# First product and gelus of the feed-forward ahead of the block's sums, GpSimd's scatter and store ahead of the slot gathers

## The chip, the cores and the metric

The kernel runs on one core of a Trainium2 chip. The metric is the device time of one execution in microseconds (us). Engines in the profile: PE (matmuls; PEld is its weight load), DVE (VectorE), ACT (ScalarE), POOL (GpSimd) and SP (SyncE, which only starts transfers).

## What is computed

A graph with 6250 nodes of width 256 and 100000 edges goes through two transformer layers (8 heads, feed-forward of width 1024) and one layer with typed relations (4 heads). Everything is float32. Cut to what matters:

```python
for l in range(2):
    xn = layernorm(h)
    q, k, v = xn @ wq[l], xn @ wk[l], xn @ wv[l]        # + biases
    scores = (q[dst] * k[src]).sum(per head) * scale
    attn = softmax of scores over the edges of each dst # each node also has an edge to itself
    agg = segment_sum(attn * v[src], dst)               # 0 where a node has no edge
    h = h + agg @ wo[l] + bo[l]
    h = h + gelu(layernorm(h) @ w1[l] + b1[l]) @ w2[l] + b2[l]
# third layer: the same attention, with a relation vector added to k by edge type, no feed-forward,
# then a layernorm; the result is added to x
```

## The kernel before, in words

A first stage sorts the nodes by their number of edges, in descending order, and puts them into 49 blocks of 128 nodes, one node per partition. Each edge of a node is a slot. Slots are worked on in chunks of four (CH = 4) and rounds of up to six chunks (CPS = 6, 24 slots); a block has `earlier` full rounds and a last round of `filled` chunks. As the blocks are sorted, the first two need two rounds, then come blocks of six, five, four and three chunks, and the last has two.

Each of the three layers runs over the 49 blocks. Every engine has its own loop with the order of its work written out by hand, and engines wait for each other by semaphores. An iteration b works on several blocks at once, each at another stage:

- GpSimd, per block b: `gather_nodes(b)` (an indirect transfer with the node's own rows), then four indirect gathers (L1208) per chunk, which fetch the key and value rows of 128 edges each, then `scatter(b - 5)` (SCATTER_LAG = 5): an indirect scatter of the next layer's keys and values (L1164) and, in the first two layers, a store of the block's record (L1178). A chunk's gathers wait for "used" (PE is done with the buffer's earlier chunk) and "taken" (VectorE has begun with the same chunk of the round before). The scatter waits for "recq" of its block (ScalarE has copied the record out, L1625 and L1626), and for the scatter and the store before it.
- VectorE: `start(b)`, then per chunk a product (L1275) and head sums (L1280). After chunk index 2 it does `finish(b-1)` (L1390, "agg"), which waits for "summed", the end of PE's sums of block b-1. Then the maxima, `second(b-2)` (L1426 or L1430), which waits for the feed-forward's second product "f2", `residual(b-1)`, scales, and a weighing pass over the chunks (L1353).
- ScalarE: exponentials, `normed1(b-1)` (L1595, writes xna), `normed2(b-2)`, `record(b-3)`, `feed_forward(b-1)` (L1583: copies the turned xna to xnaT, semaphore "xTs1"), and `hidden` (L1590): eight gelus per block, which wait for "f1" of PE's first product.
- PE: `turn_sums` (transpose of agg), `project_sums`, the next layer's projections, `turn_hidden(b-1)` (transpose of xna), `turn_normed(b-2)`, and `sums(b)`: a first matmul of the scaled accumulator (L1676), then one matmul per slot with the identity (L1682), accumulated in PSUM, and a closing one (L1685) that raises "summed". `feed_forward` (L1733) is the feed-forward's first product, `feed_out` (L1746) its second.

In the order before, PE begins iteration b with `feed_forward(b-2)`, then `turn_sums(b-1)`, then `feed_out(b-2)`. ScalarE begins iteration b with `hidden(b-2)`. So block b-2's hidden layer is computed after the sums of block b-1:

```python
if exists(b - 2) and not typed:
    feed_forward(b - 2)
if exists(b - 1):
    turn_sums(b - 1)
if exists(b - 2) and not typed:
    feed_out(b - 2)
...
if exists(b):
    sums(k, chunk0, filled)
```

Of the kernel before, what the change touches and what calls it, by code (L numbers as in the profile page):

```python
# [50 lines left out]
SCATTER_LAG = 5  # L51
# [50 lines left out]
def build(nc, x, src, dst, edge_type_64, w, out):  # L102

    with ExitStack() as ctx:
# [320 lines left out]
        def behind(b, lag):  # L425
            return nc.s_assert_within(b - lag, 0, NB - 1 - lag, skip_runtime_bounds_check_because="runs only where b is at least the lag")
# [7 lines left out]
        def exists(b):  # L434
            return not isinstance(b, int) or 0 <= b < NB
# [619 lines left out]
        for l in range(3):  # L1055
# [46 lines left out]
            with nc.Block() as block:  # L1102
# [51 lines left out]
                def _(pool):  # L1154
# [3 lines left out]
                    def scatter(b):  # L1158
                        def do(u):
                            if typed:  # L1160
                                to, of = out, rec_out[:, u, 0:D]
                            else:
                                to, of = kv_dram[l + 1], rec_out[:, u, AT_K:AT_K + 2 * D]
                            pool.indirect_dma_start(  # L1164
                                to, bass.IndirectOffsetOnAxis(ap=scatter_to[:, u:u + 1], axis=0), of, None,
                                bounds_check=N - 1, oob_is_err=False).then_inc(s["scat"], 16)
                        recorded.wait()
                        settle(pool)
                        with pool.If(b >= 1) if not isinstance(b, int) else nullcontext():
                            scattered.wait()  # L1170
                            settle(pool)
                        pick(pool, b % OUT_RING, do, range(OUT_RING))
                        if typed:
                            return
                        with pool.If(b >= 1) if not isinstance(b, int) else nullcontext():
                            stored.wait()
                            settle(pool)
                        pool.dma_start(rec_dram[l + 1][one(b)].rearrange("a p n -> p (a n)"),  # L1178
                                       flat(rec_out[:, one(b % OUT_RING), kept:kept + 4 * D])).then_inc(s["recst"], 16)
# [42 lines left out]
                    with pool.Fori(0, NB) as b:  # L1222
                        counts = blocks.next(b)
                        if not typed:
                            gather_nodes(b)

                        last, _, earlier, rounds_before = counts
                        with pool.Fori(0, earlier + 1) as j:
                            k = round_number(rounds_before + j)
                            chunks_left = pool.snap((earlier - j) * CPS + last, min_val=1, max_val=KMAX * CPS)  # L1230
                            pool.wait_ge(s["idx"], 16 * (k + 1))
                            settle(pool)
                            pick(pool, k % 2, lambda u: gather_round(u, k, chunks_left))
                            pool.nop()
                        with pool.If(b >= SCATTER_LAG):
                            scatter(behind(b, SCATTER_LAG))
                            pool.nop()
                    for b in range(NB - SCATTER_LAG, NB):
                        scatter(b)
# [270 lines left out]
                def _(act):  # L1510
# [76 lines left out]
                    def hidden(b):  # L1587
                        for f in range(KF):
                            act.wait_ge(s["f1"], b * 2 + f // 4 + 1)
                            nc.scalar.activation(gT[:, f, :], ps_big[:, f // 4, (f % 4) * P:(f % 4 + 1) * P], ACT.Gelu,  # L1590
                                                 bias=b_1[:, l, f:f + 1]).then_inc(s["g"], 1)
# [18 lines left out]
                    def turn_normed(b):  # L1610
                        act.wait_ge(s["xT2"], b + 1)
                        for c in range(KD):
                            if l == 0:
                                ins = nc.scalar.activation(xnbT[:, c, :], ps_t2[:, c, :], ACT.Identity,
                                                           scale=ln1[:, 1, 0, c:c + 1], bias=ln1[:, 1, 1, c:c + 1])
                            else:
                                ins = nc.scalar.activation(xnbT[:, c, :], ps_t2[:, c, :], ACT.Identity,
                                                           bias=query[:, c:c + 1])
                        ins.then_inc(s["xTs2"], 1)
# [6 lines left out]
                        nc.scalar.copy(flat(to[:, :, 2 * D:3 * D]), ps_w[:, 0:D]).then_inc(s["recq"], 1)  # L1626

                    def iteration(b):
                        if exists(b - 2) and not typed:
                            hidden(b - 2)  # L1630
                        if exists(b):
                            counts = blocks.next(b)
                            k, chunk0, filled = last_round(counts)
                            start(b, counts[3])
# [3 lines that stand above are left out]
                            def whole(k, chunk0, filled):  # L1638
                                if typed:
                                    relation_rows(next_round(k))  # L1640
                                exp_round(k)
                                sum_out(k)
                            earlier_rounds(act, counts, whole)
                            if typed and not last_block(b):
                                relation_rows(next_round(k))
                            exp_round(k, None if last_block(b) else b + 1)
                        if exists(b - 1):
                            act.wait_ge(s["var1"], b)
                            deviation(0, s["sd1"])
                        if exists(b - 2) and not typed:  # L1650
                            act.wait_ge(s["var2"], b - 1)
                            deviation(1, s["sd2"])
                        if exists(b - 1):
                            normed1(b - 1)
                        if exists(b - 2) and not typed:
                            normed2(b - 2)
                        if exists(b - 3) and not typed:
                            record(b - 3)
                        if exists(b - 1) and not typed:
                            feed_forward(b - 1)  # L1660
                        if exists(b - 2) and not typed:
                            turn_normed(b - 2)
                        if exists(b):
                            free_unused(k, filled)

# [6 lines left out]
                def _(pe):  # L1672
# [92 lines left out]

                    def iteration(b):
                        if exists(b - 2) and not typed:
                            feed_forward(b - 2)
                        if exists(b - 1):
                            turn_sums(b - 1)  # L1770
                        if exists(b - 2) and not typed:
                            feed_out(b - 2)
                        if exists(b - 3) and not typed:
                            pe.wait_ge(s["xTs2"], b - 2)
                            settle(pe)
                        if exists(b - 1):
                            project_sums(b - 1)
                        if exists(b - 3) and not typed:
                            next_kv(b - 3)
                        if exists(b):  # L1780
                            counts = blocks.next(b)
                            k, chunk0, filled = last_round(counts)

                            def whole(k, chunk0, filled):
                                if typed:
                                    relation_rows(next_round(k))
                                sums(k, chunk0, filled)
                            earlier_rounds(pe, counts, whole)
                            if typed and not last_block(b):
                                relation_rows(next_round(k))  # L1790
                        if exists(b - 3) and not typed:
                            next_q(b - 3)
                        if exists(b - 1) and not typed:
                            turn_hidden(b - 1)
                        if exists(b - 2) and not typed:
                            turn_normed(b - 2)
                        if exists(b):
                            sums(k, chunk0, filled)

# [44 lines left out]
```

## Time and profile before

| | us |
|---|---|
| median of 3 runs | 5024.66 (5020.74 to 5026.26) |
| the profiled execution | 5024.01 |
| its span, first to last instruction | 5022.3 |
| mean granted clock of PE | 0.81 |

| engine | busy us | share of the span |
|---|---|---|
| PE | 3719.8 | 74% |
| VectorE | 3718.6 | 74% |
| GpSimd | 3123.3 | 62% |
| ScalarE | 1841.1 | 37% |

Busy shares are means over stages with different limits. GpSimd's busy time doesn't hold what it spends between two transfers. The layers begin at about 581, 2023 and 3480 us of the span. Gathers of a layer thin out from 24 per block to 8 as the blocks get shorter.

### The profile page before, as it was taken

The numbers are of one execution on the slowest core, as the hardware profiler recorded it, in microseconds if no ns is written. First come the engines' busy times: TensorE is split into PE (matmuls) and PEld (weight loads), VectorE is DVE, ScalarE is ACT, GpSimd is POOL, SyncE is SP. The second block draws the span as 40 slices with busy tenths as digits, with TensorE's granted clock in tenths as the row PEclk, the third lists the DMA queues.
The fourth block names the chain that finished last, engine by engine and source line by source line (L and its number), as shares of the span: only waits on it lengthen the run. The fifth ranks groups of instructions, "written<-read, shape, count | busy, mean of one in ns | idle before, by whom it ended". The sixth has DMA issues, their size and how long they took to land. (4 is left out here: it accounts for less than half of the span.)

```text
span 5022.3 us, 98945 instructions
## 1 busy us (share of the span) xinstructions
PE 3719.8 (74%) x17128; PEld 2742.9 (55%) x17129; DVE 3718.6 (74%) x6299; ACT 1841.1 (37%) x4006; POOL 3123.3 (62%) x3165
## 2 busy tenths in 40 slices
PE   8864367888888999377888889886566666666665
PEld 6432146666666676255666666664455555555544
DVE  7623377777788886577777888873799999888866
ACT  3532213333444445033333444444223333333333
POOL 0042267777777774577777777763677777666553
PEclk9876778888899999688888999998677766666666
DMA  3452656766676663566666766663466655555442
GB/s 119 164 143 79 149 163 189 212 199 191 203 213 202 190 208 119 162 191 209 207 201 191 222 213 201 201 191 100 140 178 193 178 170 164 174 154 157 134 142 69
DMA packets 370070, 864.59 MB, mean 172 GB/s; under 512 B 146801, under 2 KB 159559, under 8 KB 370006
## 3 DMA queue, kind: packets, MB, share of 16 engines
q0 software_dynamic: 246192, 731.47, 49.2%
q1 hardware_dynamic: 123496, 131.61, 8.4%
q10 hardware_dynamic: 318, 0.84, 0.0%
q8 instruction: 18, 0.29, 0.0%
q14 instruction: 46, 0.38, 0.0%
HBM read 791.84 MB, written 143.30 MB: 186 GB/s over the span
## 5 line engine op out<-in xcount | busy, mean ns | idle before, releaser
L1208 POOL DMA_INDIRECT kv<-kv_dram,idx x2616 | 2692.2, 1029 | 1091.7 <-issue 795.0
L1682 PE MATMUL ps_acc<-kv,ident 128*128 x5232 | 1400.5, 434 | 86.5 <-DVE kv L1353 85.4
L1682 PEld LDWEIGHTS ps_acc<-kv,ident 128*128 128x128 f32 x5232 | 1150.0, 223 | 356.8 <-issue 163.4
L1275 DVE TENSOR_TENSOR kv<-kv,ps_q 128x1024 f32 x654 | 785.9, 1214 | 360.6 <-DMA kv<-kv_dram,idx 252.3
L1280 DVE TENSOR_REDUCE sc<-kv 128x32 f32 (+2 forms) x654 | 784.8, 1210 | 13.6 <-DVE kv L1275 12.9
L1353 DVE TENSOR_TENSOR kv<-kv,ps_q x654 | 753.2, 1214 | 13.2 <-issue 0.2
L1590 ACT ACT_TABLE_LOAD x98 | 125.7, 1283 | 855.4 <-PE ps_acc L1685 429.2
L1676 PE MATMUL ps_acc<-acc_scaled,ident 128*128 128x256 f32 x306 | 147.4, 578 | 356.6 <-DVE zrun L1345 352.2
L1733 PE MATMUL ps_big<-xnaT,w_ffn 128*128 128x128 f32 x3136 | 374.1, 278 | 2.9 <-ACT xnaT L1583 2.9
L1746 PE MATMUL ps_w<-w_ffn,shared 128*128 128x256 f32 x1568 | 368.0, 388 | 0.0
L1733 PEld LDWEIGHTS ps_big<-xnaT,w_ffn 128*128 128x128 f32 x3136 | 357.9, 192 | 14.9 <-issue 3.8
L474 PE MATMUL ps_kv<-w_qkv,xnbT 128*128 128x512 f32 x588 | 330.3, 689 | 0.0
L1746 PEld LDWEIGHTS ps_w<-w_ffn,shared 128*128 128x128 f32 x1568 | 292.2, 191 | 48.2
L1267 DVE TENSOR_TENSOR kv<-kv,w_ffn x218 | 268.4, 1231 | 66.5 <-issue 66.5
L462 PE MATMUL ps_t<-ident,xna 128*128 128x128 f32 x294 | 77.5, 354 | 312.1 <-ACT xna L1595 247.3
L1530 ACT ACT_TABLE_LOAD x94 | 120.6, 1283 | 460.1 <-DVE sm L1333 285.4
L1676 PEld LDWEIGHTS ps_acc<-acc_scaled,ident 128*128 128x128 f32 x306 | 69.4, 280 | 371.6 <-DVE zrun L1345 367.0
L1575 ACT ACTIVATE acc<-rec_in,no_edge 128x256 f32 (+1 forms) x49 | 24.9, 508 | 661.5 <-issue 661.5
L462 PEld LDWEIGHTS ps_t<-ident,xna 128*128 128x128 f32 x294 | 38.1, 167 | 366.2 <-ACT xna L1595 293.5
L1590 ACT ACTIVATE shared<-ps_big,b 128x128 f32<-128x128 f32 x784 | 221.6, 370 | 23.7 <-PE ps_big L1733 19.4
L462 PE MATMUL ps_t<-ident,agg 128*128 128x128 f32 x294 | 66.9, 313 | 194.8 <-DVE agg L1390 194.8
L474 PE MATMUL ps_t_w<-w_o,aggT 128*128 128x256 f32 x588 | 208.3, 487 | 0.0
(208 smaller groups left out, 4997.0 us busy)
## 6 DMA issues: line engine op xcount, KB each, us to landing
rec_dram<-rec_out POOLq DMA_DIRECT2D x98, 512.0 KB, 3.3
rec_in<-rec_dram SPq DMA_DIRECT2D x98, 512.0 KB, 5.0
kv<-kv_dram,idx POOLq DMA_INDIRECT x2616, 3.7
rec_by_node<-rec_in SPq DMA_DIRECT2D x49, 512.0 KB
windows<-kv SPq DMA_DIRECT2D x49, 384.0 KB
kv_dram<-rec_in SPq DMA_DIRECT2D x49, 256.0 KB
rec_out<-in_x SPq DMA_DIRECT2D x48, 128.0 KB
w_ffn<-in_L_gnn_w SPq DMA_DIRECT2D x4, 1024.0 KB, 6.6
```

The source lines that it names most:

```text
L462: mm = nc.tensor.transpose(to[:, c, :], of[:, c * P:(c + 1) * P], ident[:])
L474: mm = nc.tensor.matmul(to, ofT[:, c, :], wt[:, c, a:z], start=False, stop=(c == KD - 1))
L1208: pool.indirect_dma_start(kv[:, u * W + slot, :], None, kv_dram[l], bass.IndirectOffsetOnAxis(ap=idx[:, u, slot:slot + 1], axis=0), bounds ...
L1267: nc.vector.tensor_tensor(at, at, rel_of(k, c).unsqueeze(2).broadcast_to([P, CH, H, DH]), ALU.add).then_inc(s["relk"], 1)
L1275: nc.vector.tensor_tensor(at, at, q, ALU.mult).then_inc(s["mul"], 1)
L1280: nc.vector.tensor_reduce(scw[:, slice(c * CH * H, (c + 1) * CH * H) if isinstance(c, int) else bass.ds(c * (CH * H), CH * H)].rearrange(" ...
L1353: nc.vector.tensor_tensor(at, at, wt.unsqueeze(3).broadcast_to([P, CH, H, DH]), ALU.mult).then_inc(s["weighted"], 1)
L1590: nc.scalar.activation(gT[:, f, :], ps_big[:, f // 4, (f % 4) * P:(f % 4 + 1) * P], ACT.Gelu, bias=b_1[:, l, f:f + 1]).then_inc(s["g"], 1)
L1676: nc.tensor.matmul(ps_acc[:, 0:D], ident[:], acc_scaled[:], start=True, stop=False, skip_group_check=True)
L1682: mm = nc.tensor.matmul(ps_acc[:, 0:D], ident[:], at[:, :, slot, :].rearrange("p a d -> p (a d)"), start=False, stop=False, skip_group_che ...
L1733: mm = nc.tensor.matmul(to, w_1[:, c, f * P:(f + 1) * P], xnaT[:, c, :], start=(c == 0), stop=(c == KD - 1))
L1746: mm = nc.tensor.matmul(to, gT[:, f, :], w_2[:, f, :], start=False, stop=(f == KF - 1))
```

## The change

Three things move; no instruction is added or removed. On PE the first product is done for block b-1 at the end of iteration b, between `turn_normed` and `sums(b)`, where it was done for block b-2 at the start; the second product stands alone at the start, ahead of `turn_sums`. On ScalarE the gelus follow one step behind, for block b-1 at the end of iteration b. On GpSimd the scatter and store of block b-5 come after `gather_nodes(b)` and before the block's slot gathers, where they came after them.

```diff
 # GpSimd
                         if not typed:
                             gather_nodes(b)
 
+                        with pool.If(b >= SCATTER_LAG):
+                            scatter(behind(b, SCATTER_LAG))
+                            pool.nop()
                         last, _, earlier, rounds_before = counts
                         with pool.Fori(0, earlier + 1) as j:
...
                             pick(pool, k % 2, lambda u: gather_round(u, k, chunks_left))
-                            pool.nop()
-                        with pool.If(b >= SCATTER_LAG):
-                            scatter(behind(b, SCATTER_LAG))
                             pool.nop()
 # ScalarE
                     def iteration(b):
-                        if exists(b - 2) and not typed:
-                            hidden(b - 2)
                         if exists(b):
...
                         if exists(b - 2) and not typed:
                             turn_normed(b - 2)
+                        if exists(b - 1) and not typed:
+                            hidden(b - 1)
                         if exists(b):
                             free_unused(k, filled)
 # PE
                     def iteration(b):
                         if exists(b - 2) and not typed:
-                            feed_forward(b - 2)
+                            feed_out(b - 2)
                         if exists(b - 1):
                             turn_sums(b - 1)
-                        if exists(b - 2) and not typed:
-                            feed_out(b - 2)
...
                         if exists(b - 2) and not typed:
                             turn_normed(b - 2)
+                        if exists(b - 1) and not typed:
+                            feed_forward(b - 1)
                         if exists(b):
                             sums(k, chunk0, filled)
```

## Rows read from the trace of the kernel before

**Rows 1.** Costliest groups: line, engine, operation, count, busy us, mean ns, idle before

```profile
L1208 POOL DMA_INDIRECT kv<-kv_dram,idx x2616 | 2692.2, 1029 | 1091.7 <-issue 795.0
```

**Rows 2.** Timeline, five-chunk blocks of layer 0: start, us, engine, line, operation, idle before

```profile
1109.99 0.56 ACT L1625 COPY rec_out<-ps_kv 128x512 f32 x1
...
1127.67 1.03 POOL L1164 DMA_INDIRECT kv_dram<-rec_out,scatter_to  x1 [0.30 <-issue]
...
1128.70 0.58 POOL L1178 DMA_DIRECT2D rec_dram<-rec_out  x1
...
1132.15 1.00 POOL L1208 DMA_INDIRECT kv<-kv_dram,idx  x1 [0.49 <-issue]
```

**Rows 3.** Windows of layer 0, L1208 alone: stretch, us, busy (count), PE clock, DMA share

```profile
854.00:1313.10 459.10, 300.27 (x300) 0.86 0.67 199
1313.10:1770.10 457.00, 288.34 (x288) 0.91 0.68 203
1770.10:1935.50 165.40, 96.45 (x96) 0.98 0.67 202
```

**Rows 4.** Waits of GpSimd, 884.6 to 1770.1: total us, times, longest

```profile
POOL kv L1208 <- issue: 176.1, 568, 0.5
```

**Rows 5.** Waits of VectorE, 884.6 to 1770.1, then 2297.5 to 3213.3

```profile
DVE kv L1275 <- DMA kv<-kv_dram,idx: 75.0, 58, 2.8
...
DVE kv L1275 <- DMA kv<-kv_dram,idx: 68.1, 53, 2.9
```

**Rows 6.** Waits of GpSimd and of VectorE in layer 2, 3480 to 5022

```profile
POOL kv L1208 <- DVEq L1263: 205.6, 41, 10.6
...
DVE kv L1275 <- DMA kv<-kv_dram,idx: 11.8, 5, 2.5
```

**Rows 7.** Timeline of a four-chunk block of layer 0

```profile
1577.50 0.44 PE L462 MATMUL ps_t<-ident,xna 128*128 128x128 f32 x2 [1.76 <-ACT xna L1595]
...
1578.27 0.60 PE L1676 MATMUL ps_acc<-acc_scaled,ident 128*128 128x256 f32 x2
...
1578.57 0.81 ACT L1583 ACTIVATE xnaT<-ps_t,ln 128x128 f32<-128x128 f32 x2
...
1579.32 8.54 PE L1682 MATMUL ps_acc<-kv,ident 128*128 x32 [0.46 <-DVE kv L1353]
...
1587.73 3.82 PE L1733 MATMUL ps_big<-xnaT,w_ffn 128*128 128x128 f32 x32
...
1590.13 0.41 DVE L1390 TENSOR_TENSOR agg<-ps_acc,rz 128x256 f32<-128x256 f32 x1
...
1591.48 1.22 DVE L1275 TENSOR_TENSOR kv<-kv,ps_q 128x1024 f32 x1 [0.94 <-DMA kv<-kv_dram,idx]
```

**Rows 8.** Windows of the same block: stretch, us, PE busy (count), granted clock, DMA share

```profile
1578.50:1582.00 3.50, 3.04 (x8) 0.53 0.65 210
1582.00:1587.50 5.50, 5.50 (x27) 0.99 0.74 199
```

**Rows 9.** Timeline of a four-chunk block of layer 1

```profile
3022.47 0.82 ACT L1583 ACTIVATE xnaT<-ps_t,ln 128x128 f32<-128x128 f32 x2
...
3033.71 0.41 DVE L1390 TENSOR_TENSOR agg<-ps_acc,rz 128x256 f32<-128x256 f32 x1
```

**Rows 10.** Timeline of a three-chunk block of layer 0

```profile
1885.07 0.42 DVE L1426 TENSOR_TENSOR rec_out<-h,ps_w 128x256 f32 x1 [1.24 <-PE ps_w L1746]
...
1890.79 0.81 ACT L1583 ACTIVATE xnaT<-ps_t,ln 128x128 f32<-128x128 f32 x2
...
1891.54 5.42 PE L1682 MATMUL ps_acc<-kv,ident 128*128 x24 [0.45 <-DVE kv L1353]
...
1901.62 0.41 DVE L1390 TENSOR_TENSOR agg<-ps_acc,rz 128x256 f32<-128x256 f32 x1
```

**Rows 11.** Timeline of a five-chunk block of layer 0

```profile
1141.11 0.81 ACT L1583 ACTIVATE xnaT<-ps_t,ln 128x128 f32<-128x128 f32 x2
...
1153.51 0.41 DVE L1390 TENSOR_TENSOR agg<-ps_acc,rz 128x256 f32<-128x256 f32 x1
```

## The prediction

> **What bounds the kernel now.** I read the costliest groups first: GpSimd's slot gathers (L1208) are busy 2692.2 us of a span of 5022.3, 1.03 us each [rows 1]. Next comes GpSimd's timeline over one block boundary: scatter 1.03 us, store of the record 0.58 us, and the next block's first gather at 1132.15 [rows 2]. Counting gathers over long stretches gives blocks and periods of layer 0: 300 gathers of blocks with five chunks (20 gathers, so 15 blocks) in 459.1 us, 30.6 each; 288 with four chunks (18 blocks) in 457.0 us, 25.4 each; 96 with three chunks (8 blocks) in 165.4 us, 20.7 each [rows 3]. Layer 1 repeats the first two within 0.4 us. Ahead of a gather GpSimd spends 176.1 us on 568 occasions, 0.31 each and never over 0.5: that is its own dispatch, no wait on another engine [rows 4]. So a gather costs 1.3 us, and 30.6 = 20 x 1.3 + 4.6 for scatter, store, node gather and branches; 25.4 = 16 x 1.3 + 4.6. In these blocks GpSimd is the bound, and VectorE waits for gathered data: 75.0 us in the 33 blocks of layer 0, 68.1 us in those of layer 1 [rows 5]. That is all the room VectorE has. In layer 2 it is the other way round: GpSimd waits 205.6 us for VectorE's "taken" (L1263), and VectorE waits only 11.8 us for data [rows 6].
>
> **The change, part by part.**
>
> *Scatter and store ahead of the gathers.* Nothing is removed: their 1.3 and 0.6 us stay in every block [rows 2]. Where GpSimd is the bound, the order of its work inside a block doesn't alter the period. Its wait for "recq" (the record of block b-5) now stands ahead of the gathers; but the copy that it waits for was made at 1109.99 (L1625), and the new place is where the node gather stands, after 1128.70 plus the store: the record is some 19 us old [rows 2], so nothing queues behind the wait. In layer 2 the move falls into GpSimd's own waits, and VectorE doesn't wait for its data there [rows 6]. Value 0; a gain is bounded by VectorE's 11.8 us.
>
> *First product and gelus ahead of the same block's sums.* No instruction is added. What changes is a serial chain. Today PE turns xna at 1577.50, starts the sums at 1578.27 (L1676) without caring for xnaT (L1583, 1578.57 to 1579.38), and ends them (L1682) at 1587.9; VectorE reaches agg (L1390) at 1590.13 and needs no wait, so PE has 2.2 us of slack [rows 7]. After the change PE must wait for xnaT, then run the first product, then the sums. The product (L1733) takes 3.82 us at full clock [rows 7], 7.64 at half.
>
> Sums at full clock take 5.42 us for three chunks [rows 10], so 7.23 for four and 9.03 for five. The four-chunk sums of rows 7 took 8.54: 1.3 us went to a stretch, 1578.5 to 1582, in which the granted clock is 0.53, close to the lower level of 1.2 GHz; after it the clock is 0.99 [rows 8]. PE had idled 1.76 us before its turn [rows 7]. That gap stays: the first product has left the stretch ahead of it, so PE is not busier there. The low stretch then falls on the first product instead of the sums. I take today's loss, 1.3 to 1.5 us, and so 5.2 us for the product, with 3.82 and 7.64 as bounds.
>
> The sums then end, counted from the start of xnaT: 0.81 (xnaT) + 5.2 + 1.05 (L1676 to the first slot, rows 7) + sums + 0.2 (the closing matmul). VectorE's agg is counted from the same start:
> - four chunks, layer 0: 14.5, agg at 11.56 [rows 7]: a stall of 2.9 us.
> - four chunks, layer 1: 14.5 against 11.24 [rows 9], where xnaT comes later behind one more copy of ScalarE: 3.3 us.
> - five chunks, layer 0: 16.3 against 12.40 [rows 11]: 3.9 us; layer 1 with the same 0.3 us on top, 4.2.
>
> Stalls: layer 0, 18 x 2.9 + 15 x 3.9 = 111 us; layer 1, 18 x 3.3 + 15 x 4.2 = 122 us. They are covered by VectorE's waits for data, which lie mostly behind agg (0.94 us at 1591.48, rows 7) and vanish when it comes late: 75 and 68 us [rows 5]. Net +36 and +54 us: VectorE, waiting for PE, replaces GpSimd as the bound. Five six-chunk blocks per layer I cost at nothing: one chunk more costs GpSimd 5.2 us and VectorE three passes of 1.2 us, so the cover grows by 1.6 us, and the stall by 1.0 (3.9 - 2.9).
>
> *Three-chunk blocks* (8 per layer) take 20.7 us by the count, against 12 x 1.3 + 4.6 = 20.2 of GpSimd's own, so they are VectorE's already. The clock stays at 0.98 [rows 3]. Sums end at 0.81 + 3.82 + 1.05 + 5.42 + 0.2 = 11.3 against an agg at 10.83 [rows 10]: a stall of 0.5. But the wait of "second" for the second product, 1.24 us (L1426, rows 10), ends, because the gelus are long done: 0.8 x 8 = 6 us gained in layer 0, and nothing in layer 1, where xnaT is later.
>
> *Drain of a layer.* The last block's sums come 0.3 + 0.81 + 3.82 = 4.9 us later, with nothing to cover that. The second product of the block before, earlier by at most the 3.82 us, gives some of it back: 1 to 5 us lost per layer, I take 2.5, so 5 us.
>
> Sum: 36 + 54 - 6 + 5 = +89 us. The profiled execution took 5024.0 us (span 5022.3 and 1.7 around it), the median of three is 5024.7. Forecast: 5113 us.
>
> **A rule against it.** The clock is 0.53 in a stretch that follows PE's idling, and 0.99 afterwards [rows 8]. The Trainium skill, page "TensorE: Matmul & The Clock Gate", section "Why this matters for your kernels", advises against idle gaps between bursts of matmuls, since the engine drops to its lower clock after them. By that rule alone the product, put straight behind two waits for ScalarE, runs wholly at half clock, and the sum would be rival A's; by the row only part of it does.
>
> **The rivals.**
> (A) The whole first product runs at half clock, 7.64 us. Each stall grows by 2.4 us in 66 blocks: +161, 5274 us. For it: the wait for xnaT adds a second gap. Against: in rows 8 the low stretch ends 4.5 us after PE resumes at 1577.5, and the product would start 1.9 us after that point. Chance 0.15.
> (B) PE stays at full clock, 3.82 us. Stalls fall to 1.5, 1.9, 2.5 and 2.8 us: 65 us in layer 0, inside its 75 of waits for data, and 76 in layer 1, 8 more than its 68. With -6 and +5: 5025 to 5040. For it: the clock of the three-chunk blocks [rows 3]. Against: rows 8. Chance 0.2.
> (C) Faster: the sums don't come late enough to stall anything, and only gains are left, 1.24 us in each of 16 tail blocks and up to 3.82 in each drain: -28 us, 4996. It decides if the shift of the sums stays under PE's slack of 2.2 us at four chunks, against 4.9 at full clock, or if cover swallows all stalls. More than that it can't be: where GpSimd is the bound, its work is unchanged. Chance 0.08.
> (D) GpSimd's new place does something: a wait for "recq" ahead of the gathers delays them. Each us of it costs 66 us where GpSimd still is the bound; with two, 5245. Against: the record's age, 19 us. Chance 0.05.
>
> **How the numbers follow.** The forecast's own range, from half to double the loss of clock, is 5050 to 5170, chance 0.52. Three runs of the kernel spread by 0.1%; 0.2% (10 us) is about what can be told from no change. Half of B is within that, half beyond it on the slow side; so faster 0.08, within 0.2% 0.12 (with a little of the forecast's low end), slower 0.80. The range reaches from B's lower end, past the forecast's upper one, towards A: 5022 to 5200. Below it lies most of C, above it A and D.
>
> **What would show it.** Right: agg (L1390) waiting 2.5 to 4.5 us for the sums in four- and five-chunk blocks, where it waits for nothing now; VectorE's waits for data there nearly gone; GpSimd waiting for "taken" in four-chunk blocks, whose period grows to 26.5 to 28 us; five-chunk ones at 31 us or a little more; first products longer than 3.82 us; no L1426 waits in the tail; layer 2 unchanged. Wrong: agg without waits and gathers as dense as now (B or C), products near 7.6 us (A), GpSimd waiting ahead of its scatter (D).

## The result, and the profile after

With the change the kernel takes 5129.53 us (median of eight runs, 5125.79 to 5133.66), beside 5025.92 us (5020.74 to 5031.27) of the kernel before on the same chip: a ratio of 1.0206, with a 95% interval of 1.0195 to 1.0217. That is 104 us lost, where 89 were forecast; the time lies in the range, 16.5 us above the forecast of 5113. The profiled execution's span is 5129.8 us, 107.5 longer than before. The total hides terms that missed on both sides, so the terms matter more here than the sum.

First the costliest groups of the kernel after (line, engine, operation, count, busy us and mean ns, idle before and its main releaser):

```profile
L1208 POOL DMA_INDIRECT kv<-kv_dram,idx x2616 | 2692.1, 1029 | 1158.8 <-issue 860.0
L1682 PE MATMUL ps_acc<-kv,ident 128*128 x5232 | 1283.9, 408 | 72.1 <-DVE kv L1353 71.5
L1733 PE MATMUL ps_big<-xnaT,w_ffn 128*128 128x128 f32 x3136 | 545.6, 355 | 118.0 <-ACT xnaT L1583 118.0
L1390 DVE TENSOR_TENSOR agg<-ps_acc,rz 128x256 f32<-128x256 f32 x147 | 61.5, 418 | 290.3 <-PE ps_acc L1685 290.3
```

and the same groups of the kernel before, those that were not shown ahead of the prediction:

```profile
L1682 PE MATMUL ps_acc<-kv,ident 128*128 x5232 | 1400.5, 434 | 86.5 <-DVE kv L1353 85.4 <-issue 0.9
L1733 PE MATMUL ps_big<-xnaT,w_ffn 128*128 128x128 f32 x3136 | 374.1, 278 | 2.9 <-ACT xnaT L1583 2.9
L1390 DVE TENSOR_TENSOR agg<-ps_acc,rz 128x256 f32<-128x256 f32 x147 | 60.6, 412 | 27.1 <-PE ps_acc L1685 27.1
```

Read the idle time first: agg (L1390) waits 290.3 us for the sums, where it waited 27.1. The busy times tell why: the first product (L1733) grew from 374.1 to 545.6 us, that is, in its 98 blocks, from 3.82 us each to 5.57, while the sums (L1682) shrank by 117. The slow stretch of TensorE's clock has moved from the sums onto the product. The gathers [rows 1] are as busy as before to 0.1 us, but the idle time ahead of them, put down to "issue", rose from 795.0 to 860.0.

One four-chunk block of layer 1, of the kernel after, answers to [rows 7, 9] (start, us, engine, line, operation, idle before):

```profile
3099.94 0.69 PE L462 MATMUL ps_t<-ident,xna 128*128 128x128 f32 x2 [2.40 <-ACT xna L1595]
...
3101.55 0.82 ACT L1583 ACTIVATE xnaT<-ps_t,ln 128x128 f32<-128x128 f32 x2
...
3102.52 5.59 PE L1733 MATMUL ps_big<-xnaT,w_ffn 128*128 128x128 f32 x32 [1.40 <-ACT xnaT L1583]
...
3107.95 0.60 PE L1676 MATMUL ps_acc<-acc_scaled,ident 128*128 128x256 f32 x2
...
3108.38 7.07 PE L1682 MATMUL ps_acc<-kv,ident 128*128 x32
...
3115.52 0.42 DVE L1390 TENSOR_TENSOR agg<-ps_acc,rz 128x256 f32<-128x256 f32 x1 [3.06 <-PE ps_acc L1685]
...
3128.85 0.82 ACT L1583 ACTIVATE xnaT<-ps_t,ln 128x128 f32<-128x128 f32 x2
```

This is a ring. From xnaT to agg 13.97 us pass (xnaT, product, sums), from agg to the next xnaT 13.33 (projection, norm and the chunk that VectorE has in between): 27.30 us, the period of these blocks. Before, nothing closed this ring, since the sums did not wait for xnaT. The clock in this block (stretch, us, TensorE busy and count, granted clock, DMA share, GB/s):

```profile
3098.00:3102.50 4.50, 1.18 (x4) 0.66 0.87 308
3102.50:3105.00 2.50, 2.48 (x12) 0.50 0.52 166
3105.00:3107.90 2.90, 2.90 (x22) 0.78 0.01 0
3107.90:3115.30 7.40, 7.40 (x37) 1.00 0.44 156
```

TensorE idles 2.40 us before its turn of xna and 1.40 before the product; then the clock is 0.50, the lower level of 1.2 GHz, for the product's first 2.5 us, and full when the sums begin.

The slot gathers of the kernel after by stretch, five- and four-chunk blocks of layer 0, then of layer 1 (us, busy and count, granted clock, DMA share, GB/s) answer to [rows 3]:

```profile
885.40:1351.90 466.50, 296.53 (x296) 0.88 0.66 195
1351.90:1824.20 472.30, 286.36 (x286) 0.91 0.67 197
...
2368.20:2840.40 472.20, 299.30 (x299) 0.88 0.65 199
2840.40:3334.00 493.60, 285.22 (x286) 0.88 0.62 191
```

A stretch goes from agg to agg and holds 15 five-chunk or 18 four-chunk blocks, so the periods are 31.1 and 26.2 us in layer 0, 31.5 and 27.4 in layer 1.

The prediction named signs to look for, and two of them came in part only. VectorE's waits for gathered data are gone in layer 1, but in layer 0 (885.4 to 1824.2; total us, times, longest) half of the 75.0 us of [rows 5] is left:

```profile
DVE agg L1390 <- PE ps_acc L1685: 78.0, 31, 5.0
DVE kv L1275 <- DMA kv<-kv_dram,idx: 37.4, 38, 2.8
```

And GpSimd hardly waits for "taken": 2.4 us in this stretch and 0.9 in the same blocks of layer 1 (2368.2 to 3334). Where the sums come late it waits for "used" instead, that is, for TensorE's sums to free a buffer. Run 2 below shows this most clearly, in layer 1's four-chunk blocks (2812.4 to 3305.1):

```profile
POOL kv L1208 <- PE ps_acc L1682: 28.9, 27, 4.5
```

Layer 0's four-chunk blocks take 26.2 us, less than the 27.30 of the ring above, and GpSimd's own timeline at a block boundary shows a second loss (start, us, line, idle before); it answers to [rows 2]:

```profile
1103.06 1.00 POOL L1208 DMA_INDIRECT kv<-kv_dram,idx  x1 [0.30 <-issue]
1104.05 0.21 POOL L1196 COPY node_at<-node_rank  x1
1105.56 1.02 POOL L1187 DMA_INDIRECT rec_in<-rec_by_node,node_at  x1 [1.30 <-issue]
1107.08 1.03 POOL L1164 DMA_INDIRECT kv_dram<-rec_out,scatter_to  x1 [0.50 <-issue]
1108.11 0.58 POOL L1178 DMA_DIRECT2D rec_dram<-rec_out  x1
1109.59 1.05 POOL L1208 DMA_INDIRECT kv<-kv_dram,idx  x1 [0.90 <-issue]
```

The profile shows no wait for an engine or a transfer here (that is what "issue" means), and still the gaps are 1.30 + 0.50 + 0.90 = 2.70 us. Over 29 such boundaries of layer 0 between 885 and 1770 us they sum to 2.6 on the mean, with two more left out that have a longer wait (see run 1); the same gaps before (0.30 ahead of the scatter, 1.22 ahead of the node gather, 0.40 ahead of the next slot gather) sum to 1.92.

### The profile page after: what moved, and what is told of

Same layout as the page of the kernel before. It is cut to its first block and busy times, and to the rows that moved or that the text cites. A ratio compares the mean times of both kernels' runs of the same rounds, so it can differ in the third digit from the quotient of the medians.

```text
span 5129.8 us, 98945 instructions
## 1 busy us (share of the span) xinstructions
PE 3741.2 (73%) x17128; PEld 2824.6 (55%) x17129; DVE 3722.8 (73%) x6299; ACT 1851.7 (36%) x4006; POOL 3119.3 (61%) x3165
## 5 line engine op out<-in xcount | busy, mean ns | idle before, releaser
L1208 POOL DMA_INDIRECT kv<-kv_dram,idx x2616 | 2692.1, 1029 | 1158.8 <-issue 860.0
L1682 PE MATMUL ps_acc<-kv,ident 128*128 x5232 | 1283.9, 408 | 72.1 <-DVE kv L1353 71.5
L1682 PEld LDWEIGHTS ps_acc<-kv,ident 128*128 128x128 f32 x5232 | 1078.9, 208 | 273.7 <-issue 105.7
L1733 PE MATMUL ps_big<-xnaT,w_ffn 128*128 128x128 f32 x3136 | 545.6, 355 | 118.0 <-ACT xnaT L1583 118.0
L1733 PEld LDWEIGHTS ps_big<-xnaT,w_ffn 128*128 128x128 f32 x3136 | 529.7, 268 | 148.0 <-issue 148.0
L1676 PE MATMUL ps_acc<-acc_scaled,ident 128*128 128x256 f32 x306 | 117.3, 471 | 358.3 <-DVE zrun L1345 358.3
L1578 ACT COPY acc<-rec_in 128x256 f32 (+1 forms) x98 | 39.7, 405 | 920.0 <-issue 863.9
L1390 DVE TENSOR_TENSOR agg<-ps_acc,rz 128x256 f32<-128x256 f32 x147 | 61.5, 418 | 290.3 <-PE ps_acc L1685 290.3
L1676 PEld LDWEIGHTS ps_acc<-acc_scaled,ident 128*128 128x128 f32 x306 | 53.9, 221 | 372.9 <-DVE zrun L1345 372.9
L1164 POOL DMA_INDIRECT kv_dram<-rec_out,scatter_to x98 | 100.4, 1024 | 177.5 <-issue 177.5
```

Source lines behind the costliest of these rows:

```text
L1208: pool.indirect_dma_start(kv[:, u * W + slot, :], None, kv_dram[l], bass.IndirectOffsetOnAxis(ap=idx[:, u, slot:slot + 1], axis=0), bounds ...
L1676: nc.tensor.matmul(ps_acc[:, 0:D], ident[:], acc_scaled[:], start=True, stop=False, skip_group_check=True)
L1682: mm = nc.tensor.matmul(ps_acc[:, 0:D], ident[:], at[:, :, slot, :].rearrange("p a d -> p (a d)"), start=False, stop=False, skip_group_che ...
L1733: mm = nc.tensor.matmul(to, w_1[:, c, f * P:(f + 1) * P], xnaT[:, c, :], start=(c == 0), stop=(c == KD - 1))
```

## The experiments

Ten kernels were run, in three groups, each beside the kernel before on one chip (medians 5018.36, 5022.04 and 5016.76 us); so they are compared by ratio. This table has the mean period in us from agg to agg, by layer (L0, L1) and chunks in a block, taken from each trace's own agg rows; for three chunks it is the mean of the first seven periods. It carries most of what follows.

| kernel | L0 five | L0 four | L0 three | L1 five | L1 four | L1 three | ratio (95%) |
|---|---|---|---|---|---|---|---|
| before | 30.52 | 25.36 | 21.55 | 30.54 | 25.33 | 22.77 | 1 |
| the change | 31.10 | 26.24 | 21.87 | 31.48 | 27.42 | 23.71 | 1.0206 (1.0195 to 1.0217) |
| 1: scatter and store alone | 31.25 | 26.30 | 21.24 | 31.21 | 26.36 | 22.15 | 1.0111 (1.0094 to 1.0128) |
| 2: feed-forward alone | 30.63 | 25.70 | 21.87 | 31.39 | 27.37 | 23.71 | 1.0164 (1.0147 to 1.0181) |
| 3: as 2, agg late in all layers | 30.18 | 25.10 | 20.91 | 30.21 | 25.30 | 22.79 | 1.0355 (1.0338 to 1.0373) |
| 4: as 2, TensorE kept busy | 30.51 | 25.31 | 21.34 | 31.18 | 26.05 | 22.52 | 1.0043 (1.0026 to 1.0060) |
| 5: as 3, in two layers only | 30.21 | 25.25 | 20.91 | 30.27 | 25.14 | 22.78 | 0.9991 (0.9981 to 1.0000) |
| 6: before, store by SyncE | 29.95 | 24.70 | 22.86 | 30.00 | 24.71 | 22.40 | 0.9909 (0.9893 to 0.9926) |
| 7: before, scatter in the node gap | 29.35 | 24.16 | 21.39 | 29.39 | 24.19 | 22.09 | 0.9823 (0.9807 to 0.9839) |
| 8: 6 and 7 | 28.83 | 23.71 | 22.21 | 28.84 | 24.09 | 22.22 | 0.9774 (0.9757 to 0.9790) |
| 9: 2 and 7 | 30.75 | 25.70 | 21.87 | 31.42 | 27.28 | 23.71 | 1.0169 (1.0152 to 1.0186) |
| 10: 5 and 8 | 28.58 | 23.85 | 21.03 | 28.70 | 24.54 | 22.57 | 0.9808 (0.9791 to 0.9824) |

**1. Scatter and store alone.**

```diff
+                        with pool.If(b >= SCATTER_LAG):
+                            scatter(behind(b, SCATTER_LAG))
+                            pool.nop()
                         last, _, earlier, rounds_before = counts
                         with pool.Fori(0, earlier + 1) as j:
...
-                        with pool.If(b >= SCATTER_LAG):
-                            scatter(behind(b, SCATTER_LAG))
-                            pool.nop()
```

> The kernel before with GpSimd's part alone: scatter and store of the record ahead of the slot gathers, feed-forward untouched. Theory 1 (the prediction's: the order of GpSimd's work inside a block is worth nothing, and the whole loss is the late sums): 5025 us, four-chunk period of layer 0 still 25.4 us. Theory 2 (the new order exposes GpSimd's own dispatch, 0.65 us in each block that GpSimd bounds: its gaps around scatter, store and node gather sum to 2.6 us instead of 1.9): 33 four- and five-chunk blocks in each of two layers x 0.65 = 43, and 5 to 10 for the six-chunk blocks: about 5075 us, four-chunk period 26.05. Rival 3 (the new place waits for the record, or VectorE waits for the scatter before it writes the next record's node numbers): above 5090, with waits on ACT or DVE ahead of the scatter.

Measured: 5072.11 us (5067.1 to 5076.05), 54 more than before. The prediction's zero falls. GpSimd's waits between 873.5 and 1815.7 (total us, times, longest), then the same view of the kernel before, 879.5 to 1793.8:

```profile
POOL kv L1208 <- issue: 193.0, 584, 0.9
POOL rec_in L1187 <- issue: 45.2, 34, 3.5
POOL kv_dram L1164 <- issue: 21.3, 34, 0.9
```

```profile
POOL kv L1208 <- issue: 180.8, 583, 0.5
POOL rec_in L1187 <- issue: 41.3, 34, 1.3
POOL kv_dram L1164 <- issue: 10.4, 34, 0.3
```

All of it is "issue", and none is put down to an engine or a transfer: rival D's wait for the record does not occur. The scatter alone goes from 0.3 to 0.6 us, the gathers lose 12 us, the node gather 4; together 27 us in 34 blocks. VectorE, not being the bound here, waits longer for data: 190.6 us before, 267.1 now, over both layers. It also waits for a scatter now and then (L1415, 8.1 us in all), which such a VectorE has time for. In four blocks of each of the two traces that have this place of the scatter (this run and the change) the node gather waits 3.52 us instead of some 1.2; what for was not found, and it is about 9 of the 54 us. This accounts for nearly all: a four-chunk block of layer 0 grows by 0.94 us, of which some 0.7 are the three gaps (2.6 less 1.92) and 0.26 the two waits of 3.52 us, spread over 18 blocks.

**2. Feed-forward's part alone.** The other hunks of the change, GpSimd as before.

```diff
                         if exists(b - 2) and not typed:
-                            feed_forward(b - 2)
+                            feed_out(b - 2)
...
+                        if exists(b - 1) and not typed:
+                            feed_forward(b - 1)
                         if exists(b):
                             sums(k, chunk0, filled)
```

> The kernel before with TensorE's and ScalarE's part alone: first product and gelus ahead of the same block's sums, GpSimd untouched. Theory 1 (the late sums are the whole loss): 5129 us, the same as both together. Theory 2 (they are the loss in layer 1's four-chunk blocks, +38, and in part elsewhere, while GpSimd's dispatch is most of layer 0's loss): 5070 to 5110 us; four-chunk blocks of layer 1 still at 27.3, those of layer 0 under the 26.05 that they have with both parts. If it is 5025 or less, GpSimd's part is all of the loss.

Measured: 5101.32 us (5096.64 to 5103.37), 83 more. Theory 2 holds: layer 1's four-chunk blocks keep 27.4, layer 0's fall to 25.7. The parts alone lose 54 and 83 us, together 104 and not 137. VectorE's waits in layer 0 (877 to 1799) and layer 1 (2341.5 to 3305), five- and four-chunk blocks and the last agg ahead of them:

```profile
DVE agg L1390 <- PE ps_acc L1685: 105.9, 34, 4.9
```

```profile
DVE agg L1390 <- PE ps_acc L1685: 114.7, 33, 5.3
```

The waits for gathered data [rows 5] are gone from both stretches: VectorE has changed one wait for another.

**3. Agg after all chunks.**

```diff
-BESIDE = 2
+BESIDE = 5
```

> As the run with feed-forward's part alone, and VectorE comes to agg only after all chunks of the next block instead of after two, so the late sums have up to two or three passes of VectorE more to hide behind; nothing else is different. If the sums stall VectorE at agg (theories 1 and 2 alike): most of the stall goes, 0 to 1 us left in four-chunk blocks, and the time falls by 30 us or more below the run without this, towards 5030 to 5060. If the loss is not in that wait, or is only passed on to the work behind agg (norm, turn, projections of the same block, which come later by the same amount): it stays within 10 us of it, or grows.

Measured: 5195.55 us, 177 more than before. By the time alone this is the second expectation (it "grows"), but not for its reason: the edit reaches the third layer as well, which was not thought of. There alone 174.6 us were lost. Between aggs, layers 0 and 1 are within 1 us of the kernel before in sum, and no wait for the sums is left in their five-chunk blocks. In the third layer (3560 to 5192; the kernel before, 3560 to 5022, follows) VectorE then waits for ScalarE's exponentials:

```profile
DVE acc_scaled L1341 <- ACT ps_q L1537: 227.8, 48, 9.3
```

```profile
DVE acc_scaled L1341 <- ACT ps_q L1537: 68.1, 28, 9.3
```

**4. Idle matmuls in TensorE's two gaps.** They write zeros times the identity into a buffer that nobody reads at the time, so the output stays the same.

```diff
+                        if exists(b - 2) and not typed:
+                            keep_busy(12)
                         if exists(b - 1) and not typed:
                             turn_hidden(b - 1)
                         if exists(b - 2) and not typed:
                             turn_normed(b - 2)
+                            keep_busy(6)
+                        if exists(b - 1) and not typed:
+                            feed_forward(b - 1)
```

> As the run with feed-forward's part alone, and TensorE runs 12 idle matmuls of 128x128 ahead of its wait for xna and 6 after xnb's turn, in the two gaps in which it waits, so that it stands idle less; they add no product that is used. If the first product is slow (5.6 us instead of 3.82) because the clock falls in these gaps: product near 3.9 us, the stall of layer 1's four-chunk blocks from 3.06 to about 1.3 us, so some 30 us less than without the idle matmuls. If the clock stays low, or the idle matmuls themselves come in the way of the turn (at half clock 12 of them take about 1.3 us): no gain, or up to 40 us slower. The output is unchanged.

Measured: 5040.32 us, 22 more than before and 61 fewer than run 2. A four-chunk block of layer 1:

```profile
3031.35 1.47 PE L1755 MATMUL ps_big<-zeros_b,ident_b 128*128 128x256 bf16 x12
3033.91 0.44 PE L462 MATMUL ps_t<-ident,xna 128*128 128x128 f32 x2 [1.09 <-ACT xna L1595]
...
3034.68 0.82 PE L1755 MATMUL ps_big<-zeros_b,ident_b 128*128 128x256 bf16 x6
3036.49 3.81 PE L1733 MATMUL ps_big<-xnaT,w_ffn 128*128 128x128 f32 x32 [1.00 <-ACT xnaT L1583]
```

In this block the product takes 3.81 us instead of 5.59, and the mean stall of layer 1's 18 four-chunk blocks falls from 3.1 to 1.8 us. So some 61 of feed-forward's 83 us are the clock. This comes near to rival B, though the clock is not full everywhere: the products of five-chunk blocks still take 5.0 us in layer 0 and 5.3 in layer 1 on the mean. Rival B's stalls of 1.5, 1.9, 2.5 and 2.8 us (four chunks in layer 0 and 1, then five) came out as 0.9, 1.8, 2.6 and 3.5. The Trainium skill, page "TensorE: Matmul & The Clock Gate", section "Why this matters for your kernels", advises against idle gaps between bursts of matmuls. This run agrees in direction, with a product of 3.81 us where the gaps are filled and 5.59 where they are not.

**5. Late agg in the first two layers only.**

```diff
-                            if c == BESIDE:
+                            if c == (BESIDE if typed else 5):
```

> As the run with feed-forward's part alone, with VectorE's agg after all chunks, but in the first two layers only; the third keeps it after three. In the earlier run of this kind the third layer alone grew by 174.6 us between aggs, while the first two came out within 1 us of the kernel before. If the stall at agg is the whole cost of feed-forward's part: 5015 to 5025 us, within 0.2% of the kernel before, with no wait for the sums in the four- and five-chunk blocks. If the late agg only passes the delay on: 5040 or more.

Measured: 5016.98 us, ratio 0.9991: no change that can be told. With the wait at agg gone from the four- and five-chunk blocks (4.5 us of it are left in all), the loss of feed-forward's part is gone too. What a late agg would give the kernel before was not run, so the stall's own share is not shown to the microsecond: between aggs the first six blocks of both layers lose 17 us here, and the blocks of five, four and three chunks gain 19. From agg to xnaT it is 10.9 us in a four-chunk block of layer 1, where it was 13.3: the last chunk is no longer inside the ring, and a product that still takes 5.80 us costs nothing.

```profile
3003.15 0.41 DVE L1390 TENSOR_TENSOR agg<-ps_acc,rz 128x256 f32<-128x256 f32 x1
...
3014.01 0.82 ACT L1583 ACTIVATE xnaT<-ps_t,ln 128x128 f32<-128x128 f32 x2
...
3014.98 5.80 PE L1733 MATMUL ps_big<-xnaT,w_ffn 128*128 128x128 f32 x32 [1.40 <-ACT xnaT L1583]
```

**6. Store issued by SyncE.** GpSimd's scatter stays behind the gathers.

```diff
+                        if not typed:
+                            with sp.If(b >= STORE_LAG):
+                                store_record(behind(b, STORE_LAG))
+                                sp.nop()
...
-                        pool.dma_start(rec_dram[l + 1][one(b)].rearrange("a p n -> p (a n)"),
-                                       flat(rec_out[:, one(b % OUT_RING), kept:kept + 4 * D])).then_inc(s["recst"], 16)
```

> The kernel before with one change: the store of the record is issued by SyncE, behind its loads of block b, and GpSimd issues only gathers and the scatter. If GpSimd's own issuing bounds the four- and five-chunk blocks of layers 0 and 1 (theory 2): 0.58 us less in each of 66 blocks, and 0.3 more where its dispatch goes too, and some in the six-chunk blocks: 40 to 70 us faster, 4950 to 4980, four-chunk period near 24.6. If the order and number of GpSimd's own instructions is worth nothing there (theory 1), or SyncE's loads come late behind its new wait: 5020 or slower.

Measured: 4976.48 us, 46 fewer than before, as theory 2 expected: 0.54 to 0.66 us per four- or five-chunk block, which is the store's 0.58 [rows 2] and little else. The Trainium skill, page "DMA: Bandwidth & Descriptors", section "Issuing engines are not separate DMA queues", says that a transfer issued by another engine saves only the issuing time; that agrees. It calls this time usually small beside the transfer, and so it is for one store: 0.58 us, beside a median of 3.3 us from issue to landing in the kernel before. Over the whole kernel the move is worth 46 us, because the issuing engine is the bound in most blocks.

**7. Scatter and store between the copy of the node numbers and the node gather.**

```diff
                         nc.gpsimd.tensor_copy(node_at[:, one(b % RING)], flat(node_rank[:, one(b), 0:1])).then_inc(s["node"], 1)
+                        late_scatter(b)
                         pool.wait_ge(s["node"], b + 1)
                         settle(pool)
                         pick(pool, b % RING, do, range(RING))
```

> The kernel before, with scatter and store again ahead of the slot gathers as in the change, but placed between GpSimd's copy of the node numbers and the node gather, where GpSimd waits 1.2 us in each block for its own copy. If the change's place cost 0.65 us because it exposes dispatch that gathers covered (theory 2), then here that dispatch falls into the 1.2 us of waiting: period at or under that of before, 25.0 to 25.4 us, time 4990 to 5020. If the early place as such costs (the transfers of scatter and store in the way of the gathers, or VectorE waiting for the scatter at L1415): 5050 to 5075 as with GpSimd's part alone.

Measured: 4931.87 us, 90 fewer than before, more than theory 2 expected. Scatter and store stand ahead of the slot gathers as in the change, only the node gather has gone from ahead of them to behind them, and the sign is the opposite:

```profile
1110.83 0.20 POOL L1201 COPY node_at<-node_rank  x1
1111.20 1.05 POOL L1164 DMA_INDIRECT kv_dram<-rec_out,scatter_to  x1 [0.17 <-POOL node_at L1201]
1112.26 0.58 POOL L1178 DMA_DIRECT2D rec_dram<-rec_out  x1
1113.15 1.06 POOL L1192 DMA_INDIRECT rec_in<-rec_by_node,node_at  x1 [0.30 <-DVEq L1312]
1114.51 1.01 POOL L1214 DMA_INDIRECT kv<-kv_dram,idx  x1 [0.30 <-issue]
```

The gaps are 0.17 + 0.30 + 0.30, about 0.8 us, where they were 1.92 before and 2.6 after the change. So the early place as such does not cost. Two things differ from the change: the 1.2 us between the copy and the gather that reads its result, which stood empty both before and after, now hold two instructions of work; and the first slot gather stands behind the node gather again, where it starts after 0.30 us and not 0.90.

**8. Store by SyncE and scatter in the gap.** Edits 6 and 7 together:

```diff
+                        late_scatter(b)
                         pool.wait_ge(s["node"], b + 1)
...
+                                store_record(behind(b, STORE_LAG))
```

> Both: the store issued by SyncE, and the scatter between the copy of the node numbers and the node gather. If GpSimd's issuing is the bound and the two gains add: 1.3 to 1.8 us less in each of 66 blocks, a four-chunk period near 23.8 us if VectorE can follow (its waits for data in these blocks sum to 143 us), 4900 to 4945 us. If VectorE or TensorE becomes the bound first, or one of the two has no gain: within 15 us of the better of the two alone.

Measured: 4908.62 us (4903.0 to 4909.55), 113 fewer than before: the fastest version. The gains add while VectorE can follow (five chunks, 28.8 us); in layer 1's four-chunk blocks 24.1 us is what run 7 had too, and VectorE waits for no data there any more.

**9. Feed-forward's part and the scatter in the gap.** Edits 2 and 7 together, that is the whole change with its scatter some lines further up:

```diff
+                        late_scatter(b)
                         pool.wait_ge(s["node"], b + 1)
...
+                        if exists(b - 1) and not typed:
+                            feed_forward(b - 1)
                         if exists(b):
                             sums(k, chunk0, filled)
```

> The whole change, with scatter and store not merely ahead of the gathers but between the copy of the node numbers and the node gather. GpSimd's part alone is then worth -90 us, feed-forward's part alone +83. If a block takes the longer of GpSimd's issuing and the chain of sums and agg (so that the parts don't add): blocks that stall at agg keep the periods that they have with feed-forward's part alone (27.4 us for four chunks and 31.4 for five in layer 1), most of GpSimd's gain is lost, 5070 to 5100 us. If the parts add: 5018 - 90 + 83 = 5011 us, with four-chunk blocks of layer 1 near 26.2.

Measured: 5101.33 us, ratio 1.0169 beside run 2's 1.0164. All 90 us of GpSimd's gain are lost. Two neighbouring blocks of layer 1, agg again:

```profile
3110.61 0.42 DVE L1395 TENSOR_TENSOR agg<-ps_acc,rz 128x256 f32<-128x256 f32 x1 [3.06 <-PE ps_acc L1690]
3137.92 0.42 DVE L1395 TENSOR_TENSOR agg<-ps_acc,rz 128x256 f32<-128x256 f32 x1 [3.06 <-PE ps_acc L1690]
```

27.31 us apart, with the 3.06 us of the change: the ring sets the period, whatever GpSimd does.

**10. Everything that helped, with feed-forward's part kept.** Edits 2, 5, 6 and 7:

```diff
+                            if c == (BESIDE if typed else 5):
...
+                        late_scatter(b)
...
+                                store_record(behind(b, STORE_LAG))
```

> The version that the runs point to if feed-forward's part is to be kept: first product and gelus ahead of the sums, agg after all chunks in the first two layers, store issued by SyncE, scatter in the node gap. If the stall stays hidden behind VectorE's chunks though GpSimd no longer bounds the blocks: within 15 us of the version without feed-forward's part, 4890 to 4920 us. If GpSimd's slack was what hid it (VectorE, now the bound, pays for each wait): 4930 to 4980.

Measured: 4916.98 us, ratio 0.9808, above run 8's 0.9774 by some 17 us. Layer 0's three-chunk blocks gain (21.0 us). What is lost beside run 8 is some 16 us in the first six blocks of both layers, 8 in layer 1's four-chunk blocks (24.54 instead of 24.09), where agg waits 8.7 us in all, and 9 in the last two blocks of each layer.

## Why the prediction was right, and where it was wrong

**The direction and the main mechanism were right.** The sums come late behind the first product, VectorE waits for them at agg, its waits for data vanish (all of them in run 2, in the change those of layer 1), and the low clock falls on the product. Rival A's product of 7.64 us came in no block; the longest of the change takes 6.76 us. Run 5 shows that the loss goes when agg no longer waits. By its terms (change between aggs in us; both from the traces of run 2 and of the change):

| term | predicted | feed-forward alone | the change |
|---|---|---|---|
| layer 0, four- and five-chunk blocks | +36 | +7.7 | +24.5 |
| layer 1, four- and five-chunk blocks | +54 | +49.7 | +51.8 |
| first six blocks of both layers | 0 | +11.2 | +15.6 |
| three-chunk blocks of both layers | -6 | +8.8 | +8.8 |
| last blocks and drain, both layers | +5 | +8.2 | +8.5 |
| third layer | 0 | 0 | -0.1 |
| sum | +89 | +85.6 | +109.1 |

The sum is taken between aggs. The first agg came 6.7 us earlier in run 2's trace than in that of the kernel before, and 1.5 us earlier in the change's, which the table leaves out.

**Stalls, nearly right, in part by luck.** Predicted were 2.9, 3.9, 3.3 and 4.2 us (four and five chunks, layer 0, then layer 1). Run 2 measured 2.4, 3.9, 3.1 and 3.8: 213 us instead of 233. The product was longer, 5.56 us on the mean and not 5.2; but the step from L1676 to the first slot, counted as 1.05 us, is 0.43 (3107.95 to 3108.38 in the block above), and the sums take 7.07 for four chunks, not 7.23. That these errors nearly cancel is luck. The cover was larger than the counted 143 us: a stall of 213 cost 57. The excess lies in layer 0, where a stall of 101 cost 7.7, so that 93 us were covered and not 75. "That is all the room VectorE has" failed there, since VectorE of the kernel before also waits for ScalarE (884.6 to 1770.1):

```profile
DVE rs L455 <- ACT sd L451: 13.0, 25, 0.6
```

In run 2 this wait is gone. So layer 0's net was mis-sized, +36 for +7.7.

**Scatter and store, wrong.** "Where GpSimd is the bound, the order of its work inside a block doesn't alter the period" failed: alone it costs 54 us, on top of feed-forward's part about 21 (104 less 83). It lies almost wholly in blocks that the ring doesn't bind already, those of layer 0 above all. The working priced GpSimd's instructions and took the gaps between them as a constant 4.6 us with the rest. But the gaps depend on what stands next to what: 1.92 us before, 2.6 after, 0.8 in run 7. Two of them grow in the change, the one ahead of the scatter and the one ahead of the first slot gather; why is not shown, only that the profile names no wait there. The step asked only whether the record was old enough, and rival D's wait indeed did not come. Rival C's sentence that a gain can't be more because GpSimd's work is unchanged falls with it: with the same instructions run 7 is 90 us faster.

**Three-chunk blocks and first blocks, wrong.** The wait at L1426 ended as predicted, but the clock did not stay full. Two neighbours of layer 0 in the kernel after:

```profile
1923.73 3.81 PE L1733 MATMUL ps_big<-xnaT,w_ffn 128*128 128x128 f32 x32 [1.10 <-ACT xnaT L1583]
...
1944.88 5.44 PE L1733 MATMUL ps_big<-xnaT,w_ffn 128*128 128x128 f32 x32 [1.10 <-ACT xnaT L1583]
...
1956.00 0.42 DVE L1390 TENSOR_TENSOR agg<-ps_acc,rz 128x256 f32<-128x256 f32 x1 [1.40 <-PE ps_acc L1685]
```

The wait for xnaT that the change adds, 1.10 us, makes a second gap ahead of the product; the 0.98 of [rows 3] held for a block without it. With TensorE kept busy (run 4) some of the gain is there: 21.34 instead of 21.55. For the first six blocks the working was that the cover grows faster than the stall; they lost 0.7 to 1.2 us each in run 2. The cover was there but was not used up: in layer 0 VectorE's waits for data fell only from 27.8 us (654.7 to 879.5 before) to 11.3 (648 to 877 in run 2).

**How the errors met.** Of feed-forward's terms, layer 0 and layer 1 were 33 us too high and the others 29 too low; so 89 stood against 85.6, which is luck. The change came out 16 above the forecast because the scatter's cost, taken as nothing, is some 21. That two losses in one block don't add, as the prediction had it for GpSimd and VectorE, is shown by runs 2 and 9, whose times are equal though GpSimd differs by 90 us.

**Left open:** why GpSimd's gaps ahead of the scatter and of the first slot gather grow in the change's order; what holds the node gather for 3.52 us in four blocks of each trace with the scatter in the change's place; and why the late agg makes ScalarE's exponentials late in the third layer. TensorE waits 379.8 us for agg there (3630 to 5192), where it waited 168.4 (3560 to 5022 before), but the way from there to the exponentials was not followed.

## What to carry to other kernels

An engine that issues without a pause is priced with its gaps, one by one, before and after a move: put work that is ready between an instruction and the reader of its result, and don't take the order of a saturated engine's work as free. A consumer moved ahead of other work on an in-order engine can close a ring over several engines; the ring's length is then the period, and making another engine faster gains nothing until the ring is opened, here by a later agg or by filling the gaps that lower the clock.

## What the runs showed of the hardware that was not expected

GpSimd's gap between its own small copy and an indirect transfer that reads the copied numbers is 1.1 to 1.3 us in the kernel before, and two other issues (1.05 and 0.58 us) can take its place, the first 0.17 us behind the copy. Behind a run of gathers the scatter starts after 0.30 us. In layer 0 of the change, five- and four-chunk blocks, it starts 0.34 to 0.91 us behind a single node gather, and a slot gather 0.57 to 0.92 behind a store of 0.58 us, with no wait that the profile shows. On TensorE 18 idle matmuls in two gaps, 2.3 us in all, raised the clock enough to make a product of 32 matmuls 1.78 us shorter in most of layer 1's four-chunk blocks.
